# A two-layer graph network: edge and weight preparation taken out of the setup into layer 0, and the first two gathers put into the setup

### What is the reference?

```python
# layer 0
msg = relu(h[src] + edge_attr)
aggr = segment_sum(msg, dst, num_segments=n)
z = (1.0 + eps) * h + aggr
z = relu(batchnorm(z @ W1, g1, b1))
z = relu(batchnorm(z @ W2, g2, b2))
x = layernorm(x + (z + h))
# layer 1
rhat = edge_vec / (norm(edge_vec) + 1e-12)
emb = exp(-0.5 * ((clip(r, 0, 1)[:, None] - centers) / sigma) ** 2) * NB ** 0.5 * (r <= R_MAX)[:, None]
w = mlp(emb).reshape(-1, 4, MUL)              # silu, silu, linear
# xs, xv: x times W_up0, W_up1; gathered by src, combined with w and rhat,
# summed by dst, times W_out0, W_out1
x = layernorm(x + out / 16)
```

### What was edited?

The tiles for gathered rows, edge weights, vectors and weight inputs, and the semaphores of the gathers, are allocated before the setup and stay through layer 0. In the setup, SyncE loads destination ids and eps alone, ScalarE's queue loads source ids, edge weights and edge vectors, VectorE converts the source ids ahead of the rows' choice, and GpSimd issues the gathers of the first two edge chunks when they are there. The blanking of weight tiles goes to the start of layer 0's block; the weight loads go to SyncE's steps 17 and 21 of layer 0; norms, embedding arguments, exponents, directions, embeddings and scaled weights go to VectorE's steps 31, 33, 35, 37, 41 and 45, the square root and the exponential to ScalarE's steps 34 and 38. GpSimd gathers from the third chunk on in layer 0. The bodies that move are the same operations.

```diff
+        keep = ExitStack()
+        kept = keep.enter_context(nc.sbuf_tensor("kept", [P, -(-NC // KEEP), CN], F32))
+
+
+        layer0 = ExitStack()
+        sb, pb, sem = phase(layer0)
+        own0 = sb, pb, sem
+        xg = [sb(f"xg{b}", [R, TC, D]) for b in range(ES)]
+        g_done = [sem(f"rows_gathered{b}") for b in range(ES)]
+        k_i = sb("k_i", [R, NB], I32)
+        k_f = sb("k_f", [R, NB])
+        ew = sb("ew", [R, ET])
+        xc = sb("xc", [R, ET])
+        mask = sb("mask", [R, ET])
+        ea3 = sb("ea3", [R, ET, 3])
+        sq3 = sb("sq3", [R, ET, 3])
+        nrm = sb("nrm", [R, ET])
+        tmpA, tmpB = sb("tmpA", [P, MUL]), sb("tmpB", [P, MUL])
+        mlp2_in = sb("mlp2_in", [P, 4 * MUL])
+        AHEAD0 = 2
+
+        def gather_rows(pool, k):
+            for j in range(TC):
+                pool.indirect_dma_start(
+                    out=xg[k % ES][:, j, :], out_offset=None, in_=x,
+                    in_offset=bass.IndirectOffsetOnAxis(ap=src_all[:, k * TC + j:k * TC + j + 1], axis=0),
+                    bounds_check=N - 1, oob_is_err=False).then_inc(g_done[k % ES], 16)
...
                     load(dst_i[:, :, :], edge_rows(dst), s_dst)
-                    load(src_i[:, :, :], edge_rows(src), s_src)
...
-                    load(ew_e[:, :, :], edge_rows(edge_weight), s_ew)
-                    load(ea3_e[:, :, :, :], edge_attr_3.rearrange("(h e p) c -> e h p c", e=ROWS, p=R), s_vec)
-                    load(w1[:, :], W1, s_load)
...
-                    sp.wait_ge(s_blank, 8)
-                    load(w_up[0:MUL, 0:MUL], W_up0, s_wload)
...
+                    pool.wait_ge(s_ids, 1)
+                    for k in range(AHEAD0):
+                        gather_rows(pool, k)
...
-                    act.wait_ge(s_blank, 8)
-                    for q in range(2):
...
-                    act.wait_ge(s_sqn, 1)
-                    act.activation(nrm[:, :], nrm[:, :], ACT.Sqrt).then_inc(s_nrm, 1)
-                    act.wait_ge(s_embx, 1)
-                    act.activation(emb[:, :, :], emb[:, :, :], ACT.Exp, scale=-0.5).then_inc(s_embe, 1)
+                    load(src_i[:, :, :], edge_rows(src), s_src)
+                    load(ew_e[:, :, :], edge_rows(edge_weight), s_ew)
+                    load(ea3_e[:, :, :, :], edge_attr_3.rearrange("(h e p) c -> e h p c", e=ROWS, p=R), s_vec)
 
                 @block.vector
                 def _(dve):
...
-                    dve.wait_ge(s_iota, 4)
-                    dve.tensor_copy(tile_base[:, :], base_i[:, :])
-                    dve.tensor_copy(node_iota[:, :], iota_i[:, :])
-                    ch.step(dve.tensor_copy(row_f[:, :], row_i[:, :]))
+                    dve.wait_ge(s_iota, 1)
+                    ch.step(dve.tensor_copy(tile_base[:, :], base_i[:, :]))
...
+                    dve.wait_ge(s_iota, 3)
+                    ch.step(dve.tensor_copy(row_f[:, :], row_i[:, :]))
+                    dve.wait_ge(s_src_t, 1)
+                    dve.tensor_copy(src_all[:, :], p_ids[0:R, ET:2 * ET]).then_inc(s_ids, 1)
+                    dve.tensor_copy(dst_f[:, :], p_ids[0:R, 0:ET])
...
-                    dve.wait_ge(s_src_t, 1)
-                    dve.tensor_copy(src_all[:, :], p_ids[0:R, ET:2 * ET])
-                    dve.tensor_copy(dst_f[:, :], p_ids[0:R, 0:ET])
                     dve.wait_ge(s_iota, n_iota)
+                    dve.tensor_copy(node_iota[:, :], iota_i[:, :])
+                    dve.tensor_copy(k_f[:, :], k_i[:, :])
...
-                    for t in (w_up, w_mlp1, w_outA, w_outB):
-                        dve.memset(t[:, :], 0.0).then_inc(s_blank, 1)
-                    dve.memset(w_mlp0[:, :, :], 0.0).then_inc(s_blank, 1)
-                    dve.memset(w_mlp2[:, :, :, :], 0.0).then_inc(s_blank, 1)
-                    dve.memset(tmpA[:, :], 0.0).then_inc(s_blank, 1)
-                    dve.memset(tmpB[:, :], 0.0).then_inc(s_blank, 1)
-                    dve.tensor_copy(k_f[:, :], k_i[:, :])
...
-                    ch.step(ins)
-                    ch.step(dve.tensor_tensor(sq3[:, :, :], ea3[:, :, :], ea3[:, :, :], ALU.mult))
-                    dve.tensor_reduce(nrm[:, :], sq3[:, :, :], AX_X, ALU.add).then_inc(s_sqn, 1)
...
-                    ch.step(dve.tensor_tensor(emb[:, :, :], xc[:, :].unsqueeze(2).to_broadcast([R, ET, NB]),
-                                              k_f[:, :].unsqueeze(1).to_broadcast([R, ET, NB]), ALU.subtract))
-                    dve.tensor_tensor(emb[:, :, :], emb[:, :, :], emb[:, :, :], ALU.mult).then_inc(s_embx, 1)
...
-                    dve.wait_ge(s_wload, 16 * n_wload)
-                    dve.wait_ge(s_blank, 8)
-                    for h in range(2):
...
+                        def load_mlp_weights():
+                            load(w1[:, :], W1, s_load)
+                            load(w2[:, :, :], W2.rearrange("(h p) d -> p h d", p=P), s_load)
...
+                            sp.wait_ge(s_blank, 8)
+                            load(w_up[0:MUL, 0:MUL], W_up0, s_wload)
+                            for c in range(3):
+                                load(w_up[MUL + c:P:3, MUL * (c + 1):MUL * (c + 2)], W_up1, s_wload)
...
+                        def load_output_weights():
+                            for q in range(2):
...
+                            if a == 17:
+                                load_mlp_weights()
+                            if a == 21:
+                                load_output_weights()
...
-                    def gather(k):
-                        wait_reuse(pool, m_ready, k - ES + 1)
-                        for j in range(TC):
-                            pool.indirect_dma_start(
-                                out=xg[k % ES][:, j, :], out_offset=None, in_=x,
-                                in_offset=bass.IndirectOffsetOnAxis(
-                                    ap=src_all[:, k * TC + j:k * TC + j + 1], axis=0),
-                                bounds_check=N - 1, oob_is_err=False).then_inc(g_done[k % ES], 16)
-
                     def program(slow):
                         if not slow:
-                            for k in range(EC):
-                                gather(k)
+                            for k in range(AHEAD0, EC):
+                                wait_reuse(pool, m_ready, k - ES + 1)
+                                gather_rows(pool, k)
...
+                    def blank_weights():
+                        for t in (w_up, w_mlp1, w_outA, w_outB):
...
+                    def direction_norms():
+                        ch.step(dve.tensor_tensor(sq3[:, :, :], ea3[:, :, :], ea3[:, :, :], ALU.mult))
+                        dve.tensor_reduce(nrm[:, :], sq3[:, :, :], AX_X, ALU.add).then_inc(s_sqn, 1)
+
+                    def embedding_arguments():
+                        ch.step(dve.tensor_scalar(xc[:, :], ew[:, :], 0.0, 1.0, ALU.max, ALU.min))
+                        ch.step(dve.tensor_scalar(xc[:, :], xc[:, :], float(NB - 1), None, ALU.mult))
+                        ch.step(dve.tensor_scalar(mask[:, :], ew[:, :], 1.0, float(NB) ** 0.5, ALU.is_le, ALU.mult))
+
+                    def embedding_exponents():
+                        ch.step(dve.tensor_tensor(emb[:, :, :], xc[:, :].unsqueeze(2).to_broadcast([R, ET, NB]),
+                                                  k_f[:, :].unsqueeze(1).to_broadcast([R, ET, NB]), ALU.subtract))
+                        dve.tensor_tensor(emb[:, :, :], emb[:, :, :], emb[:, :, :], ALU.mult).then_inc(s_embx, 1)
+
+                    def directions():
+                        dve.wait_ge(s_nrm, 1)
+                        ch.step(dve.tensor_scalar(nrm[:, :], nrm[:, :], 1e-12, None, ALU.add))
+                        ch.step(dve.reciprocal(nrm[:, :], nrm[:, :]))
+                        dve.tensor_tensor(rhat[:, :, :], ea3[:, :, :], nrm[:, :].unsqueeze(2).to_broadcast([R, ET, 3]),
+                                          ALU.mult)
+
+                    def embeddings():
+                        dve.wait_ge(s_embe, 1)
+                        dve.tensor_tensor(emb[:, :, :], emb[:, :, :], mask[:, :].unsqueeze(2).to_broadcast([R, ET, NB]),
+                                          ALU.mult)
+
+                    def weights():
+                        dve.wait_ge(s_load, 16 * n_load)
+                        dve.wait_ge(s_wload, 16 * n_wload)
+                        dve.wait_ge(s_blank, 8)
+                        for h in range(2):
+                            rows = slice(HM * h, HM * h + HM)
+                            dve.tensor_copy(w_mlp2[rows, h, :, 0:MUL],
...
                     def program(slow):
+                        ch.n = 0
+                        blank_weights()
                         if slow:
+                            direction_norms()
+                            embedding_arguments()
+                            embedding_exponents()
+                            directions()
+                            embeddings()
```

(157 more changed lines are left out.)

### Where does the old version spend its time?

One profiled execution on the slowest core, in us unless ns is written; L12 is line 12 of the kernel. 1 busy time (PEld: TensorE's weight loads), 2 busy tenths in 40 slices (PEclk: granted clock), 3 DMA queues, 4 the chain that ended last, 5 costly groups with the idle time before them and its releaser, 6 DMA issues. The chain is left out here.

```text
span 1600.4 us, 27758 instructions
## 1 busy us (share of the span) xinstructions
PE 1207.2 (75%) x7718; PEld 1045.6 (65%) x7718; DVE 1124.9 (70%) x2557; ACT 816.0 (51%) x1689; POOL 1024.3 (64%) x943
## 2 busy tenths in 40 slices
PE   3198898989789999993434441999988965888882
PEld 1198898988777777772434341776666655777772
DVE  7166565565489999995777771565665654999993
ACT  1022222222278888881787875444444420567676
POOL 1688888887055555551333433888888846999991
PEclk9999999999899999995666555999999997999996
DMA  1788899988154444426999982223332329999994
GB/s 29 137 191 188 191 212 202 205 204 192 58 161 140 136 136 142 140 83 182 298 319 312 329 270 87 68 80 86 88 80 81 80 67 182 228 277 276 273 266 129
DMA packets 273459, 272.25 MB, mean 170 GB/s; under 512 B 38103, under 2 KB 254840, under 8 KB 267090
## 3 DMA queue, kind: packets, MB, share of 16 engines
q1 hardware_dynamic: 175095, 174.25, 44.8%
q0 software_dynamic: 36000, 51.67, 11.5%
q10 hardware_dynamic: 62245, 44.84, 9.0%
HBM read 167.85 MB, written 102.40 MB: 169 GB/s over the span
## 5 line engine op out<-in xcount | busy, mean ns | idle before, releaser
L802 POOL DMA_INDIRECT xg<-in_x_dram,src_all x200 | 291.0, 1455 | 100.8 <-issue 100.2
L1246 ACT ACTIVATE norm_o<-norm_u,norm_nb,norm_var 125x128 f32<-125x128 f32 x800 | 317.0, 479 | 37.8 <-issue 36.1
L1401 POOL DMA_INDIRECT x1g<-x_after_layer,src_all x200 | 255.8, 1279 | 71.5 <-issue 71.2
L1635 POOL TENSOR_SCALAR hot<-node_iota,loc 125x125 f32<-125x125 f32 x300 | 230.9, 788 | 30.6 <-POOLq L168 22.1
L1656 PE MATMUL p_agg<-message_ring,hot 125*125 x1600 | 203.6, 282 | 50.4 <-issue 31.5
L1656 PEld LDWEIGHTS p_agg<-message_ring,hot 125*125 125x125 f32 x1600 | 186.0, 191 | 68.1 <-issue 68.1
L878 PE MATMUL p_agg<-message_ring,hot 125*125 x1600 | 197.7, 278 | 23.5 <-DVE hot L831 23.5
L878 PEld LDWEIGHTS p_agg<-message_ring,hot 125*125 125x125 f32 x1600 | 189.5, 194 | 23.8 <-issue 23.8
L1340 PE MATMUL p_r<-ident,r 128*125 128x128 f32 x400 | 93.6, 426 | 140.0 <-POOL r L1314 140.0
L1340 PEld LDWEIGHTS p_r<-ident,r 128*125 128x125 f32 x400 | 87.3, 306 | 146.4 <-issue 86.3
L1037 POOL TENSOR_TENSOR zt_rest<-zt_in,zt_rounded 128x500 fp32r<-128x500 f32 x75 | 121.1, 1615 | 86.7 <-ACT zt_rounded L1078 86.7
(11 more groups left out here) (209 smaller groups left out, 2510.4 us busy)
## 6 DMA issues: line engine op xcount, KB each, us to landing
xs<-in_x_dram SPq DMA_DIRECT2D x25, 896.0 KB
x2s<-in_x_dram SPq DMA_DIRECT2D x25, 896.0 KB
x_after_layer<-norm_o POOLq DMA_DIRECT2D x25, 896.0 KB
x3s<-x_after_layer SPq DMA_DIRECT2D x25, 896.0 KB
out_dram<-norm_o ACTq DMA_DIRECT2D x25, 896.0 KB
z_transposed<-zt SPq DMA_DIRECT2D x75, 250.0 KB, 7.8
zt_in<-z_transposed SPq DMA_DIRECT2D x75, 250.0 KB
z_transposed<-y ACTq DMA_DIRECT2D x75, 250.0 KB, 2.3
```

Source lines behind the costliest of these rows:

```text
L802: pool.indirect_dma_start(out=xg[k % ES][:, j, :], out_offset=None, in_=x, in_offset=bass.IndirectOffsetOnAxis(ap=src_all[:, k * TC + j:k ...
L1246: ins = act.activation(self.o[h][:, b % QD, j, :], self.u[b][:, j, :], ACT.Identity, bias=self.nb[h][:, g:g + 1], scale=self.var[h][:, g:g ...
L1401: pool.indirect_dma_start(out=xg[k % ES][:, j, :], out_offset=None, in_=x1_dram, in_offset=bass.IndirectOffsetOnAxis(ap=src_all[:, k * TC ...
L1635: ins = pool.tensor_scalar(hot[c % 4][:, g, :], node_iota[0:R, :], loc[:, t, k:k + 1], None, ALU.is_equal)
```

### How fast was the old version?

| what | value |
|---|---|
| time, median of 3 | 1604.99 us (1601.35 to 1605.93) |
| the profiled execution | 1602.04 us, span 1600.4 us |
| busy share of the span: PE, DVE, ACT, POOL | 75%, 70%, 51%, 64% |
| row gathers of layer 0 (L802, POOL) | 200, 291.0 us busy, mean 1455 ns, 100.8 us idle before them |
| adds of attributes (L825, DVE) | 50, 34.6 us busy, 121.9 us idle before them, for gathered rows |
| aggregation of layer 0 (L878, PE) | 1600, 197.7 us busy, mean 278 ns |

### What was predicted before the run?

Layer 0 was taken as bound by GpSimd's row gathers, one every 1.76 us. Setup 16 us and early gathers 14 us, together 30 us, minus 3 us for added work: 1605 - 27 = 1578 us, range 1568 to 1590.

### What happened to the run time?

Change in run time: -1.5%.

The changed kernel takes 1581.94 us (median of 4, 1577.62 to 1587.89) against 1605.46 us of the kernel before in the same comparison; the ratio is 0.9845, with a 95% interval of 0.9814 to 0.9876, which is 20 to 30 us. The profiled execution took 1582.16 us, its span is 1580.5 us.

A forecast was written before the change was run, and what follows sets the result against it.

The forecast's parts named there:

- GpSimd's row gathers bound layer 0: Layer 0: 200 gathers issued one every 1.76 us, so its end follows the end of the gathers, which start after the setup.
- 16 us from the shorter setup: Setup: with only copies of weights and vectors left on VectorE, it should end near 23 us, 16 us earlier.
- 14 us from eight gathers in the setup: Setup: eight gathers fit before its end, leaving layer 0 with 192 gathers, 14 us fewer.
- 3 us off for VectorE's added work between the steps: Layer 0: about 15 us of added VectorE work falls in idle time; 3 us deducted for lengthened gathers and lumps.
- what follows layer 0 only moves: Stages behind layer 0: they only move, with no change in length.
- The feared wait for late weight loads: Layer 0: late small loads hold VectorE and attribute loads queue behind; over 30 us gives some 1612 us; slower 0.03.

### Why was the prediction right?

The prediction gave 1578 us, 27 us less; measured were 1581.94 us, 23.5 us less, and in a second comparison 1578.16 us against 1609.58, 31 us less. The way it gave is the way it went; that the first number came so close is in part luck, since two misses offset each other: layer 0's end moved by 31 and 33 us in the two profiles of the changed kernel instead of by 27, and the stages behind it, which the prediction put at no change, gave back 11 and 2 us.

- *That GpSimd's row gathers bound layer 0* held, and it is the main cause of the result: 200 gathers are issued one every 1.76 us, GpSimd waits less than 1 us in all for a free buffer, and whatever lets the last gather go out earlier shortens the kernel. The traces show the last gather 30.7 us earlier (365.7 against 396.4 us) and the last z of layer 0 30.9 us earlier. In all six profiles, of both kernels and of the runs that change a part of them, the last z starts 28.6 to 29.4 us behind the last gather. With all gathers left in layer 0, the first sum on TensorE came only 5.9 us later than in the changed kernel but the last gather 14.6 us later, and the layer ended 14.5 us later.
- *16 us from the shorter setup* was right: VectorE's last setup instruction ends at 22.8 us instead of 39.4, and the first gather issued in layer 0 is at 30.6 us instead of 46.1. The wait between the two blocks stayed, 7.8 us in place of 6.7. With this part alone the kernel took 1591.4 us against 1609.6, and its last gather was 16.1 us earlier.
- *14 us from eight gathers in the setup* was right: with this part alone, put into the kernel before, the last gather was 13.8 us earlier and the time 1591.9 us against 1609.6. They cost the setup next to nothing, since it was busy until 22.8 us and they were issued by 21.4 us; the first gather of layer 0 stands at 30.6 us with them and at 29.6 us without. The two parts add up by the trace: 16.1 and 13.8 are 29.9 us, and both together gave 30.7. In the times each part alone was worth some 18 us and both 31 us, with intervals of 12 to 17 us, too wide to test that sum.
- *3 us off for VectorE's added work between the steps* were not seen: the gathers go out every 1.755 and 1.743 us with it in two profiles, and every 1.761 us in the kernel before; with all 200 gathers left in layer 0 beside that work it was 1.762 us. It isn't free in general: with the preparation done twice the interval was 1.769 us and the last gather 3 to 5 us later, where two profiles of one kernel lie 2 us apart. That most of it lies where VectorE waits anyway (it sat idle 95.5 us for gathered rows) fits these numbers.
- *That what follows layer 0 only moves* is the step that was not exact. In the first profile 31 us at layer 0's end had become 20 us at the kernel's end. The product stage was 5.1 us longer, since ten casts on VectorE took 1.74 instead of 0.67 us, each started while a subtraction on GpSimd was running. The same kernel profiled again had one such cast and a stage of 274.6 us, exactly that of the kernel before. So this loss varies from execution to execution, with how VectorE and GpSimd happen to fall into step. Whether the new start of the stage makes the bad rhythm likelier stays open: three of four profiles with the shorter setup had 7 to 10 long casts, neither of the two with the long one had more than one. The row normalization was 6.2 us longer in that profile and 2.8 us in the next, with the same instructions. The two profiles with the long setup had 214.1 and 215.5 us, the four with the shorter one 217.1 to 221.7 us; so a loss of some 2 to 6 us that comes with the shorter setup is not ruled out by these few profiles, and not shown by them either. In that stage the DMA engines were busy throughout (a share of 0.99 to 1.00) and moved 300 GB/s in the kernel before, 291 and 296 in the changed one; why the rate differs stays open.
- *The feared wait for late weight loads* (VectorE standing at the weights, and attributes queued behind them) did not come: the attributes and node rows, on the same queue, delayed nothing after the first add (2.0 us), and layer 0 ended as early as its gathers allowed.

The Trainium skill's page "SBUF — State Buffer", section "SBUF: two separate sides", says that VectorE and GpSimd share one pair of ports, that of an operation on GpSimd and one on VectorE that wants the pair (in a two-port mode, or with two inputs from SBUF beside a GpSimd operation that reads SBUF) whichever starts first holds it for its whole instruction, and that the other fully blocks. The trace agrees for the cast: started 0.18 us behind a GpSimd subtraction of 1.39 us it ended 0.53 us after it, and lasted 1.74 us instead of 0.67. No run here shows in which mode the cast works.

### What carries over to other kernels?

Where one engine issues a fixed number of transfers at a steady pace and waits for nothing, the stage ends a fixed time after its first issue; then work that stands ahead of that first issue is worth its full length, and so is each transfer that can go out earlier, beside work that is busy anyway. That holds while the next engine has room: here the gathers for a node chunk (two of them) took 3.5 us, and TensorE's work on it 3.07 us where nothing held it up (sums starting at 391.03, 394.10 and 397.17 us in the kernel before). Look also at what the pace itself is made of: here some 37 of 350 us were gathers longer than the shortest, nearly all beside VectorE's one-hots. Put the displaced work where its engine waits for those transfers, and compare the stage's end in the two traces before the kernel's end. A loss that shows behind the stage should be looked at in a second profile of the same kernel before it is put down to the change, or to chance.

### What did the runs show of the hardware?

A cast of 128x1000 values on VectorE took 0.67 us or 1.74 us: 1.74 where a GpSimd subtraction was running when it started (most often for 0.2 us), 0.67 where none was, in all six profiles. Once in that rhythm, every second chunk paid, 0.58 us per two chunks, for up to twenty chunks, and then the stage ran in the regular rhythm to its end. It came and went between executions of one kernel, and with it 5 us of 1580.

An indirect gather of 125 rows of 512 bytes took 1.27 us at the least on GpSimd, with 0.30 us to the next. Of the 85 in the kernel before that took over 1.35 us, up to 2.3, 83 overlapped a one-hot comparison on VectorE; that this is the cause was not tried.
